# Self-edges counted through TensorE, written-out edge rows, and edge keys laid out by row

### What does this kernel compute?

```
x = normal((3125, 256)); src, dst = concat of 25000 random pairs, the same pairs reversed, and 3125 loops, sorted by dst
def _L0_gnn_ref(h, ..., rows, cols):            # rows = src, cols = dst
    s = einsum('edh,edh->eh', q[rows], k[cols])
    m = segment_max(s, rows);  e = exp(s - m[rows]);  attn = e / segment_sum(e, rows)[rows]
    return segment_sum(attn[:, None, :] * v[cols], rows).reshape(n, -1) @ Wo + bo
def _gat_layer(h_in, W, a_s, a_d, b, src, dst, n):   # twice, gelu behind each; n more loops appended
    e = leaky_relu(alpha_s[src] + alpha_d[dst], 0.2)
    alpha = softmax of e over the edges with the same dst
    return segment_sum(h[src] * alpha[:, :, None], dst) + b
x = x + _L0_gnn_ref(layernorm(x), ...)
x = x + _L0_ffn_ref(layernorm(x), ...)          # 8 experts, the best 2 of each node
x = x + _L1_gnn_ref(layernorm(x), ...)
x = x + _L1_ffn_ref(layernorm(x), ...)          # 4 experts and a shared one
```

### Which lines change?

1. **Self-edges.** ScalarE makes the one-hot alone, in 25 squares of 128x416 with the tile's number as bias and 13 cuts of 128x800. TensorE adds 32 products of 25 columns per row into `node_loops`, lane by tile, each row four rows behind the histogram's (LOOP_LAG), the last four behind the class sums. VectorE cuts the counts into two digits (five steps); in both graphs GpSimd multiplies them with the tile's one-hot, TensorE sums them into the new order (50 products) and ScalarE copies the result to `g.loops`. The table `loop_rows`, its stores and the 50 indirect loads are gone.
2. **Rows written out.** Histogram (VectorE, TensorE) and ranking (SyncE, ScalarE, VectorE, TensorE) have the 13 rows as code, with constant addresses. Row 0 is no longer loaded again at the end, and its one-hots are not made.
3. **Key layout.** `key_parts` is (3, 13, 8, 512): a row's 4096 values stand together, so a lane's load is one run of 8 KB in place of eight of 1 KB. SyncE stores each graph's keys with 8 DMAs of 13 rows.
4. **LEAST_ROUNDS** 16 to 28: all four first index loads of each attend go without the list.

The diff, cut to its core:

```diff
-FIRST_LOOP_ROWS = 5
+LOOP_LAG = 4
+LOOP_DIGIT = 256
...
-LEAST_ROUNDS = 16
+LEAST_ROUNDS = 28
...
-                    sp.dma_start(ends[i].key_parts.rearrange("h (p e) -> p h e", e=ROWE), part_b[i][:, :, :]).then_inc(stored, 16)
+                    for q in range(CHAINS):
+                        sp.dma_start(ends[i].key_parts[:, :, q, :].rearrange("h u e -> u h e"), part_b[i][q * EU:(q + 1) * EU, :, :]).then_inc(stored, 16)
...
+            loops_ps, loop_val = a.ps("loops_ps", [P, NT]), a.sb("loop_val", [P, 2, NT, NT], BF16)
+            loops_cut, loops_valued, loops_placed, loops_ready = (
+                a.sem(x) for x in ("loops_cut", "loops_valued", "loops_placed", "loops_ready"))
...
+                oh_loop, loops_i = a.sb("oh_loop", [P, EU, XC, NT], BF16), a.sb("loops_i", [P, 3, NT], I32)
+                node_loops = a.ps("node_loops", [P, NT])
...
-                    with dve.Fori(0, EU) as u:
+                    for u in range(EU):
...
+                    if count_loops:
+                        dve.wait_ge(loops_summed, EU)
+                        step(dve.tensor_copy(loops_i[:, 0, :], node_loops[:, :]))
+                        step(dve.tensor_single_scalar(loops_i[:, 1, :], loops_i[:, 0, :], LOOP_DIGIT - 1, ALU.bitwise_and))
+                        step(dve.tensor_single_scalar(loops_i[:, 2, :], loops_i[:, 0, :], 8, ALU.logical_shift_right))
+                        step(dve.tensor_copy(c.loop_digits[:, :, :], loops_i[:, 1:3, :]))
+                        dve.tensor_scalar(c.loop_digits[:, 1, :], c.loop_digits[:, 1, :], float(LOOP_DIGIT), None, ALU.mult).then_inc(loops_cut, 1)
...
-                    if count_loops:
-                        with pool.Fori(0, EU) as u:
-                            pool.tensor_tensor(oh_loop[:, bass.ds(u, 1), :, :].rearrange("p a t l -> p (a t) l"),
-                                               g.hi_c[:, bass.ds(u, 1), :, :].rearrange("p a x q -> p (a x q)").unsqueeze(2).to_broadcast([P, XC, LOOP_TILE]),
-                                               c.iota_b[:, LOOP_TILE:2 * LOOP_TILE].unsqueeze(1).to_broadcast([P, XC, LOOP_TILE]), ALU.subtract).then_inc(loop_off, 1)
...
+                    if count_loops:
+                        pool.wait_ge(loops_cut, 1)
+                    for k in range(2):
+                        pool.tensor_tensor(loop_val[:, k, :, :], oh_tile[:, :, :], c.loop_digits[:, k, :].unsqueeze(2).to_broadcast([P, NT, NT]),
+                                           ALU.mult).then_inc(loops_valued, 1)
+                    pool.wait_ge(loops_valued, 2)
...
-                        with act.Fori(0, EU) as u:
-                            of_u = oh_loop[:, bass.ds(u, 1), :, :].rearrange("p a t l -> p (a t l)")
-                            act.wait_ge(loop_off, u + 1)
-                            act.sem_inc(g.passed, 1)
-                            act.activation(of_u, of_u, ACT.Square).then_inc(loop_squared, 1)
-                            act.wait_ge(loop_squared, u + 1)
-                            act.sem_inc(g.passed, 1)
-                            act.activation(of_u, of_u, ACT.Relu, scale=-1.0, bias=c.ones[:, 0:1]).then_inc(loop_ohs, 1)
+                        for t in range(NT):
+                            act.activation(oh_loop[:, :, :, t], g.hi_c[:, :, :, :].rearrange("p u x q -> p u (x q)"), ACT.Square, scale=-1.0,
+                                           bias=c.iota_f[:, LOOP_TILE + t:LOOP_TILE + t + 1]).then_inc(loop_squared, 1)
+                        act.wait_ge(loop_squared, NT)
+                        for u in range(EU):
+                            act.activation(oh_loop[:, u, :, :], oh_loop[:, u, :, :], ACT.Relu, scale=-1.0, bias=c.ones[:, 0:1]).then_inc(loop_ohs, 1)
...
-                    if count_loops:
-                        act.wait_ge(loops_summed, EU)
-                        act.activation(loops_sb[:, :, :], loops_ps[:, :, :], ACT.Copy).then_inc(loops_copied, 1)
-                        act.wait_ge(loops_joined, 1)
-                        act.activation(loops_by_tile[:, :], loop_sums[:, :], ACT.Copy).then_inc(loops_ready, 1)
-                        act.wait_ge(loops_ready, 1)
+                    act.wait_ge(loops_placed, 1)
+                    act.activation(g.loops[:, :], loops_ps[:, :], ACT.Copy).then_inc(loops_ready, 1)
+                    act.wait_ge(loops_ready, 1)
...
-                    def loop_rows(first, end):
-
-                        with pe.Fori(first, end) as u:
-                            pe.wait_ge(loop_ohs, u + 1)
-                            for x in range(XC // EX):
-                                of_x = slice(x * EX, (x + 1) * EX)
-                                last = pe.matmul(loops_ps[:, :, :].rearrange("p t l -> p (t l)"),
-                                                 oh_loop[:, bass.ds(u, 1), of_x, :].rearrange("p a t l -> p (a t l)"),
-                                                 oh_lo[:, bass.ds(u, 1), of_x, :].rearrange("p a t l -> p (a t l)"),
-                                                 start=False, stop=True, skip_group_check=True)
-                            last.then_inc(loops_summed, 1)
-
-                    if count_loops:
-                        pe.matmul(loops_ps[:, :, :].rearrange("p t l -> p (t l)"), c.zeros[:, :].bitcast(F16), c.iota_h[:, :], start=True, stop=True)
+                    def loop_row(u):
+                        pe.wait_ge(loop_ohs, u + 1)
+                        for t in range(XC):
+                            last = pe.matmul(node_loops[:, :], oh_lo[:, u, t, :], oh_loop[:, u, t, :], start=(u == 0 and t == 0),
+                                             stop=(u == EU - 1 and t == XC - 1), skip_group_check=True)
+                        last.then_inc(loops_summed, 1)
...
-                    with pe.Fori(0, EU) as u:
+                    for u in range(EU):
                         pe.wait_ge(ohs, u * 2 + 2)
                         row(u)
+                        if count_loops and u >= LOOP_LAG:
+                            loop_row(u - LOOP_LAG)
...
-                        loop_rows(0, FIRST_LOOP_ROWS)
+                        for u in range(EU - LOOP_LAG, EU):
+                            loop_row(u)
...
-                    if count_loops:
-                        loop_rows(FIRST_LOOP_ROWS, EU)
-                        pe.wait_ge(loops_copied, 1)
-                        for t in range(EX):
-                            last = pe.matmul(loop_sums[:, :], c.ident[:, t * LOOP_TILE:t * LOOP_TILE + NT], loops_sb[:, t, :], start=(t == 0), stop=(t == EX - 1))
-                        last.then_inc(loops_joined, 1)
+                    pe.wait_ge(loops_valued, 2)
+                    for t in range(NT):
+                        for k in range(2):
+                            last = pe.matmul(loops_ps[:, :], oh_lane[:, t, :], loop_val[:, k, t, :],
+                                             start=(t == 0 and k == 0), stop=(t == NT - 1 and k == 1))
+                    last.then_inc(loops_placed, 1)
...
-            def row_loop(eng, row):
-
-                row(0, 0, 0, True)
-                with eng.Fori(0, EU // 2) as i:
-                    for k in (1, 2):
-                        row(i * 2 + k, k % 2, i, False)
+            def each_row(row):
+
+                for u in range(EU):
+                    row(u, u % 2, u == 0)
...
-                    digits = lambda h, r, n: kp[h, :, bass.ds(r, 1), :].rearrange("q a e -> (q a) e").unsqueeze(0).to_broadcast([n, CHAINS, ROWE])
+                    digits = lambda h, r, n: g.key_parts[h, r, :, :].rearrange("(o q) e -> o (q e)", o=1).to_broadcast([n, CHAINS * ROWE])
...
-                        sp.dma_start(parts_bc[:, 0, :, :], digits(0, r, P)).then_inc(lo_in, 16)
+                        sp.dma_start(parts_bc[:, 0, :, :].rearrange("p q e -> p (q e)"), digits(0, r, P)).then_inc(lo_in, 16)
...
-                            sp.dma_start(parts_bc[h * P // 2:(h + 1) * P // 2, 1, :, :], digits(1 + h, r, P // 2)).then_inc(key_in, 16)
+                            sp.dma_start(parts_bc[h * P // 2:(h + 1) * P // 2, 1, :, :].rearrange("p q e -> p (q e)"), digits(1 + h, r, P // 2)).then_inc(key_in, 16)
...
-                    if count_loops:
-                        for lo, hi in ((0, DUMMY // P), (DUMMY // P, NT)):
-                            sp.dma_start(loop_rows[table_row(lo):table_row(lo) + (hi - lo) * P, :].rearrange("(t p) o -> t (p o)", p=P),
-                                         loops_by_tile[lo:hi, :]).then_inc(loops_out, 16)
...
-                    with sp.Fori(0, EU) as r:
+                    for r in range(last_u):
                         sp.wait_ge(ohT_ready, r * 2 + 1)
-                        load_low((r + 1) % EU)
+                        load_low(r + 1)
                         sp.wait_ge(ohT_ready, r * 2 + 2)
-                        sp.sem_inc(g.passed, 1)
-                        load_key((r + 1) % EU)
+                        load_key(r + 1)
...
```

(14 more changed lines are left out.)

29 lines of the change are left out of this document (10 added, 19 removed).

### What did one profiled run look like?

The page is one execution under the profiler, slowest core; times in us unless marked ns, Lnnn a source line. Parts: engine busy times, 40 slices in busy tenths (PEclk is TensorE's granted clock), DMA queues, the critical chain, the costliest instruction groups (busy, mean ns, idle before and its releaser), DMA issues. The chain is left out here.

```text
span 4129.2 us, 64690 instructions
## 1 busy us (share of the span) xinstructions
PE 2505.8 (61%) x14572; PEld 1764.4 (43%) x14586; DVE 2269.1 (55%) x6592; ACT 1371.1 (33%) x4015; POOL 1731.6 (42%) x1826
## 2 busy tenths in 40 slices
PE   7569587586835454563799954344444445434399
PEld 4348124461223333343699952233322333323288
DVE  7857798667947676766311123444445444445542
ACT  2215581246846676431244421000000100000144
POOL 1510600013056666652122246566654656665411
PEclk9579795788966677675799976776777776677789
DMA  5148300561086666632222223333443333444200
GB/s 173 39 90 195 120 14 3 136 149 63 13 250 195 191 194 185 185 109 64 68 77 76 77 63 99 105 108 105 111 104 83 94 104 108 110 110 99 77 26 18
DMA packets 260802, 432.61 MB, mean 105 GB/s; under 512 B 101193, under 2 KB 185744, under 8 KB 259832
## 3 DMA queue, kind: packets, MB, share of 16 engines
q0 software_dynamic: 92912, 316.02, 26.5%
q1 hardware_dynamic: 124824, 108.37, 10.1%
q10 hardware_dynamic: 42992, 7.34, 1.0%
HBM read 378.79 MB, written 52.78 MB: 105 GB/s over the span
## 5 line engine op out<-in xcount | busy, mean ns | idle before, releaser
L1275 PE MATMUL gt_part<-gt_wv,all_ident 128*128 128x260 f32 x1648 | 566.8, 504 | 750.7 <-DVE gt_wv L1104 657.4
L1025 POOL DMA_INDIRECT gt_rows<-h_rows,gt_idx x824 | 789.0, 958 | 505.2 <-DVE gt_wv L1104 269.9
L1275 PEld LDWEIGHTS gt_part<-gt_wv,all_ident 128*128 128x128 f32 x1648 | 394.2, 252 | 923.3 <-DVE gt_wv L1104 721.7
L1025 POOL DMA_INDIRECT att_rows<-kv_rows,att_idx x412 | 425.0, 1031 | 385.4 <-issue 176.3
L1275 PE MATMUL att_part<-att_wv,all_ident 128*128 128x264 f32 x824 | 332.0, 572 | 351.3 <-ACT att_wv L1229 203.3
L1275 PEld LDWEIGHTS att_part<-att_wv,all_ident 128*128 128x128 f32 x824 | 221.0, 283 | 462.2 <-issue 336.2
L1229 ACT ACTIVATE att_wv<-att_rows,att_wv 128x32 f32<-128x32 f32 x1504 | 341.9, 308 | 88.5 <-issue 60.4
L1104 DVE TENSOR_TENSOR gt_wv<-gt_rows,gt_exps 128x1040 f32<-128x1040 f32 (+1 forms) x224 | 260.7, 1164 | 77.6 <-ACT gt_exps L1224 49.5
L1224 ACT ACTIVATE gt_exps<-gt_score 128x20 f32<-128x20 f32 (+1 forms) x224 | 42.5, 190 | 743.1 <-issue 395.4
L1224 ACT ACT_TABLE_LOAD x57 | 73.1, 1283 | 544.5 <-issue 544.2
L1123 DVE TENSOR_TENSOR gt_acc<-gt_acc,gt_part 128x260 f32 x224 | 95.1, 425 | 224.5 <-DMA qkv_x_all<-in_x 109.2
(11 more groups left out here) (536 smaller groups left out, 5299.9 us busy)
## 6 DMA issues: line engine op xcount, KB each, us to landing
ex_w<-in_W SPq DMA_DIRECT2D x16, 1024.0 KB, 6.4
ixbs_parts_bc<-key_parts_s SPq DMA_DIRECT2D x14, 1024.0 KB
ixbs_parts_bc<-key_parts_s SPq DMA_DIRECT2D x28, 512.0 KB
ixbd_parts_bc<-key_parts_d SPq DMA_DIRECT2D x14, 1024.0 KB
ixbd_parts_bc<-key_parts_d SPq DMA_DIRECT2D x28, 512.0 KB
gt_rows<-h_rows,gt_idx POOLq DMA_INDIRECT x824
kv_rows<-qk_kv_all SPq DMA_DIRECT2D x5, 1440.0 KB, 8.4
y_rows<-ex_y POOLq DMA_DIRECT2D x55, 128.0 KB, 2.0
```

The lines of the kernel that those rows point to most:

```text
L1025: pool.indirect_dma_start(out=rows[:, k, r, :], out_offset=None, in_=table, in_offset=bass.IndirectOffsetOnAxis(ap=idx[:, k, r:r + 1], axi ...
L1275: last = pe.matmul(part[:, k, 0:h * av], c.ident[:, :], wv[:, k, first_wv + r, :, :].rearrange("p h f -> p (h f)"), start=(r == 0), stop=( ...
```

### What were the times without the change?

| | us |
|---|---|
| Median of 3 runs | 4101.75 (4097.06 to 4112.96) |
| The profiled execution, its time | 4131.15 |
| The profiled execution, its span | 4129.2 |
| Busy in the span: TensorE, VectorE, ScalarE, GpSimd | 2505.8, 2269.1, 1371.1, 1731.6 |

### What was predicted before the run?

Before the first attend, it blamed GpSimd's neighbouring work, the self-edge chain, half-rate key loads and gathers starving VectorE. Terms summed to -125.5 us from 4101.75, giving 3976; range 3932 to 4030.

### Faster or slower?

The edit saved 3.0% of the run time.

The changed kernel takes 3977.59 us (median of 4 runs, 3973.39 to 3993.83) against 4102.26 for the one before: a ratio of 0.970, 95% interval 0.9665 to 0.9735. The forecast was 3976.

A forecast was written before the change was run, and what follows sets the result against it.

The forecast's parts named there:

- Histogram: Block making and summing one-hots: without GpSimd's subtractions and TensorE's long lag, -27 us in s and -6 in d.
- The cover: Histogram: ScalarE's new squares and cuts, about 22 us, cost nothing if ready before TensorE wants the first row at 142.6.
- End of the block: After the histogram's counts: 8.0 us of self-edge chain go in s, new small steps and products come; -5.7 s, +1.2 d.
- Ranking: Rows paced by key loads: dropped extra row, steady rows at 8.9 us and earlier start give -14.4 in s, -15.6 in d.
- the 14th row: Ranking: the unused last key one-hot and its wait go, saving 5.7 us after the 13th row's exposed work.
- The rival with freed loads: Ranking: long runs let key loads move at full rate, 7.3 us a row, a further 35 us, 3941; chance 0.17.
- Window loop: Removing 25 self-edge gathers per graph from GpSimd's queue ends VectorE's stall: -31 us each, bounds 0 and -36.
- The 4.5 that I held back in d: Window loop of d: 4.5 us of the 35.5 lost there was not counted as gain, for its first x gathers.
- Edge keys: Ahead of the histogram: SyncE's 16 stores at 0.42 us each replace two issues; +4 us, range +3 to +24.
- Attend: First index loads go without the list; no gain, as VectorE starts there later than they land for other reasons.
- One sign by which the prediction said that it would be wrong: TensorE waits for "issue" in the written-out histogram and ranking rows would show the forecast wrong; no size given.
- the rival of late code: Histogram and ranking: 52 written-out rows arrive late, 3.6 us each, 187 us in all, 4163 us; chance 0.04.

The follow-up runs named there:

- Experiments 9 and 10: First: changed kernel with GpSimd's 13 subtractions back in s's histogram, counts at 213.9 us. Second: changed kernel with d's histogram as loops, that block 118.5 us against 111.6.
- experiment 3: The changed kernel with the edge keys stored, loaded and shaped as before the change (runs of 1 KB): 3973.5 us, ratio 0.970.
- experiment 6: The changed kernel with the two key parts loaded into even and odd lanes instead of lower and upper halves: 3965.6 us in its one execution.
- Experiments 1 and 2: First: changed kernel with 25 small gathers put back at the head of each window loop, 4031.5 us. Second: the same with a wait after every five, 3996.0 us.
- experiment 11: The changed kernel with LEAST_ROUNDS back at 16: 3979.1 us, ratio 0.967.
- after: The changed kernel itself, as profiled after the change: 3977.59 us, ratio 0.970 to the kernel before.
- looped_rank: The changed kernel with the ranking's rows as loops again and the new key layout kept: 4004.0 us, ratio 0.975.

### Why was the prediction right, and where its steps were off?

The mechanisms that the prediction named are the ones the runs show, and its terms came out within 5.5 us each. That the sum was right to half a microsecond in the profiled stages (124.9 against 125.5) is luck: the errors cancel, and the window loop of d alone varies by 5 us between executions.

1. *Histogram* (-27 and -6): measured -28.1 and -7.0 to the counts. Experiments 9 and 10 hold its two halves apart: GpSimd's neighbour in s (22.2 us), TensorE's register work, put back in d alone (6.9). The "2 us of TensorE behind the last one-hot" were 1.1. The price of ScalarE's squares was wrong by a factor of 5.6 (2.4 us against 0.43): I scaled by columns from an instruction that wrote them in one run. That the step of 25 values in the writes is what costs is likely but not tested by itself. The cover held only since TensorE, with fixed addresses, needs a fifth of the row for each 32 products.
2. *End of the block* (-5.7 and +1.2): -32.0+28.1 = -3.9 and -5.1+7.0 = +1.9. GpSimd's two products held VectorE's steps by 1.9 us in s (1.12 and 1.76 us in place of 0.21 and 0.81) and by some 1.1 in d, where 1.2 was forecast for each. In s the self-edge chain's 8.0 us went nearly whole: from VectorE's last step to the ranking's first load it is 0.9 us in place of 8.4.
3. *Ranking* (-14.4 and -15.6): -12.9 and -12.8. The mis-sized parts are the steady row, 8.9 forecast and 9.09 (s) and 9.32 (d) measured, so -5.6 and -5.3 in place of -7.7 and -8.9, and the 14th row, -4.8 and -4.2 in place of -5.7; the start gave 2.5 and 3.3 in place of 1. The 0.2 us credited to long runs is not there (experiment 3), and most of what VectorE gained went into the wait for the key load. The rival with freed loads was right in what binds, wrong in that long runs would free them; alternate lanes do (experiment 6), and then a row takes (341.4-241.2)/12 = 8.4 with its slow first one, 7.8 without it (7.3 in the rival).
4. *Window loop* (-31 and -31): -31.1 and -36.5. Experiments 1 and 2 show the cause as argued: the 25 gathers in an unbroken run. The 4.5 that I held back in d for x gathers were not needed: five at a time they cost d little. d even passed the bound of -36.
5. *Edge keys* (+4): +5.5; one store of 2.1 us in place of 0.42 makes the difference.
6. *Attend* (0): nothing that the totals show (experiment 11).

One sign by which the prediction said that it would be wrong did come: TensorE shows waits for "issue" in the written-out rows. Of the waits of TensorE, two rows of after, two of looped_rank, and the instruction queue of after's page (34 packets before):

```profile
PE ixbs_same L645 <- issue: 4.5, 2, 2.9
PE ixbd_same L645 <- issue: 4.3, 2, 2.6
```

```profile
PE ixbs_same L647 <- issue: 3.0, 5, 1.3
PE ixbd_same L647 <- issue: 2.2, 5, 0.5
```

```profile
q8 instruction: 74, 1.21, 0.1%
```

They lie in the ranking alone, up to 2.9 us each, about 20 us over both graphs; none shows in the histogram. With the ranking's rows as loops (experiment 4) it is 7.2 us, at most 1.3 each, and 4.8 in the kernel before, so most of them come with the writing out. In the ranking VectorE waits for the key load meanwhile, so what they cost can't be told from these runs, but writing out gained 9.7 to 14.7 us a ranking in spite of them: the rival of late code was wrong in its price of 3.6 us for each row. That the waits are code being fetched was not tried. What stays open too is what in the chip makes VectorE wait while GpSimd sends gathers in an unbroken run; the runs show when it happens, not why.

### What carries over to other kernels?

Look at each stage for the engine's neighbours, not only for its releasers: an idle time charged to "issue" beside a long run of gathers on another engine was worth 60 us, and pausing the run gave most of it (44 of 58 in experiments 1 and 2). A transfer that keeps the DMA engines busy at half the rate of its neighbour is a question of where it writes and how it is cut, and one of four ways of cutting (halves, one load with two outer steps, alternate lanes, 64 pairs) decided between some 139, 348, 121 and 119 us a ranking for the same bytes. Scale a duration only within one access pattern.

### What was not expected of the hardware?

- Loads into lanes 0 to 63 and 64 to 127, one behind the other, moved at about 200 GB/s; into even and odd lanes at 374 to 468 GB/s.
- A load with two outer steps moved 54 GB/s and made a ranking of 138 us one of 348.
- A ScalarE Square of 128x416 whose writes are 25 values apart took 2.40 us; a contiguous Relu of 128x800 took 0.95.
- 25 gathers in an unbroken run cost the window loop 29 us, in fives 4 to 10 us; the gathers themselves took 0.95 us in the run and 1.06 in fives.
